# A selective-scan kernel: the first B row broadcast straight from SBUF, and the column projections two to four periods later

**Trace summary.** How to read it: one execution, slowest core, us unless ns; L and a number is a source line. 1 busy time by engine, 2 the same in 40 slices (tenths; PEclk the granted TensorE clock), 3 DMA queues, 4 the chain that set the end, 5 groups by cost and what they waited for, 6 DMA issues and landing times.

```text
span 660.0 us, 7590 instructions; the slowest of 8 cores (654.4 to 660.0 us)
## 1 busy us (share of the span) xinstructions
PE 547.1 (83%) x2611; PEld 288.2 (44%) x2611; DVE 534.5 (81%) x566; ACT 490.5 (74%) x873; POOL 379.1 (57%) x188
## 2 busy tenths in 40 slices
PE   8988687768787898878776878799898998888986
PEld 3543343334342344334343434235697643433463
DVE  3788999999999577999999999954542655889745
ACT  5888879788984589887978898532366655999952
POOL 2799989699888167998989988903142000000000
PEclk9978888888889997888888888997799799989999
DMA  8156767966642005474472643100000120000000
GB/s 233 28 142 170 197 158 164 196 143 159 124 109 50 0 16 129 119 172 126 111 183 77 168 117 112 46 0 1 0 1 1 49 113 0 1 1 1 1 1 8
DMA packets 18325, 56.53 MB, mean 86 GB/s; under 512 B 3272, under 2 KB 5960, under 8 KB 18160
## 3 DMA queue, kind: packets, MB, share of 16 engines
q1 hardware_dynamic: 18288, 56.06, 34.5%
HBM read 45.40 MB, written 1.21 MB: 71 GB/s over the span
## 4 chain that ended last, share of the span: by engine, by line
ACT 40%; PE 38%; DVE 14%; issue 5%; POOL 3%; DVEq 0%; POOLq 0%; ACTq 0%
ACT fourth L789 18%; DVE prod L1138 7%; PE P_m L1578 5%; PE P_b L1578 5%; PE P_y L1462 4%; ACT P_b L811 4%; ACT P_m L811 3%; PE P_y L1828 2%; ACT spare L811 2%; ACT delta L1011 2%; PE P_b L1532 2%; ACT soft L1011 2%; PE P_c L1462 2%; ACT spare L1011 2%; ACT fourth L1011 2%
## 5 line engine op out<-in xcount | busy, mean ns | idle before, releaser
L789 ACT ACTIVATE fourth<-padded,b_turned 128x128 f32<-128x128 f32 x464 | 143.3, 388 | 11.4 <-PE P_b L1578 11.4
L605 POOL TENSOR_TENSOR prod<-prod,spare 128x1024 f32<-128x1024 f32 x44 | 103.1, 2365 | 12.8 <-DVE prod L1138 12.8
L1578 PE MATMUL P_m<-shared_weights,fourth 128*128 128x128 f32 x256 | 46.4, 339 | 61.7 <-ACT fourth L789 61.7
L1138 DVE TENSOR_TENSOR_SCAN prod<-spare,P_m 128x1024 f32<-128x1024 f32 x32 | 73.0, 2282 | 8.9 <-ACT spare L811 5.6
L1462 PE MATMUL P_y<-state,shared_weights 128*64 128x512 f32 x288 | 74.0, 631 | 4.8 <-DVE state L1148 4.4
L1578 PEld LDWEIGHTS P_m<-shared_weights,fourth 128*128 128x128 f32 x256 | 37.2, 175 | 90.6 <-ACT fourth L789 85.8
L1138 DVE TENSOR_TENSOR_SCAN state<-P_m,fourth 128x1024 f32<-128x1024 f32 x32 | 72.6, 2268 | 4.6 <-issue 3.2
L1138 DVE TENSOR_TENSOR_SCAN prod<-spare,P_b 128x1024 f32<-128x1024 f32 x32 | 72.4, 2262 | 0.7 <-PE P_b L1578 0.7
L1138 DVE TENSOR_TENSOR_SCAN state<-P_b,nrm 128x1024 f32<-128x1024 f32 x32 | 72.5, 2267 | 0.0
L1148 DVE TENSOR_TENSOR state<-state,P_c 128x1024 f32<-128x1024 f32 x60 | 69.8, 1206 | 0.4 <-PE P_c L1462 0.4
L1462 PE MATMUL P_y<-prod,shared_weights 128*64 128x512 f32 x288 | 68.8, 595 | 0.0
(11 more groups left out here) (353 smaller groups left out, 1083.9 us busy)
## 6 DMA issues: line engine op xcount, KB each, us to landing
spare<-bc_store SPq DMA_DIRECT2D x88, 256.0 KB, 4.3
fourth<-bc_store SPq DMA_DIRECT2D x44, 256.0 KB, 4.4
soft<-soft SPq DMA_DIRECT2D x18, 256.0 KB, 5.5
shared_weights<-in_shared_w SPq DMA_DIRECT2D x15, 239.5 KB, 6.2
lqhk<-delta SPq DMA_DIRECT2D x12, 256.0 KB, 5.5
delta<-gate_store SPq DMA_DIRECT2D x4, 512.0 KB, 7.0
delta<-delta SPq DMA_DIRECT2D x6, 256.0 KB, 6.8
delta<-in_pick_w SPq DMA_DIRECT2D x1, 1024.0 KB, 11.0
```

The lines of the kernel that those rows point to most:

```text
L605: last = nc.gpsimd.tensor_tensor(place(pair, dh), place(pair, dh), slots[load % 3], ALU.mult)
L789: last = nc.scalar.activation(to, du, ACT.Identity, scale=b_turned[:, kk // 2, n:n + 1])
L1138: nc.vector.tensor_tensor_scan(place(pair, dh)[:, back], decay[:, back], drive[:, back], 0.0, ALU.mult, ALU.add).then_inc(scanned.sem, 1)
L1578: last = nc.tensor.transpose((P_m, P_b)[dh][:, b * 128:b * 128 + 128], turned_drive[:, dh, b * 128:b * 128 + 128], sw("ident"))
```

**Old kernel.**

- time, median of 3 runs: 662.26 us (659.55 to 662.54)
- profiled execution, its own time: 663.07 us
- its span, slowest core (3): 660.0 us
- spans of the eight cores: 654.4 to 660.0 us
- busy: TensorE, VectorE, ScalarE, GpSimd: 547.1, 534.5, 490.5, 379.1 us
- VectorE scans: 128, of 2.26 to 2.28 us in the mean

**Reference program.**

```python
x_row = xc.reshape(B, D_INNER, L)                      # D_INNER 128, L 1024
x_col = jnp.transpose(xc, (0, 1, 3, 2)).reshape(B, D_INNER, L)
xs = jnp.stack([x_row, x_col, x_row[..., ::-1], x_col[..., ::-1]], axis=1)
x_dbl = jnp.einsum('bkdl,kcd->bkcl', xs, x_proj_w)
dts, Bs, Cs = jnp.split(x_dbl, [DT_RANK, DT_RANK + D_STATE], axis=2)   # 4, 16, 16 rows
dts = jnp.einsum('bkrl,kdr->bkdl', dts, dt_proj_w)
delta = jax.nn.softplus(dts + dt_proj_b[None, :, :, None])
def step(h, inp):                                      # along L
    ut, dt, bt, ct = inp
    dA = jnp.exp(dt[..., None] * A)
    h = dA * h + dt[..., None] * bt[:, :, None, :] * ut[..., None]
    y = jnp.sum(h * ct[:, :, None, :], axis=-1)
    return (h, y)
```

**Patch.** For the first B row (pair 1) two DMAs read rows of `bc_rows` in SBUF, each row 64 times out of one partition, as soon as they are copied there, ahead of the store to DRAM; all other rows come from DRAM as before, the first C row being the one that now waits for the store. The copy of the row projections into `parts` goes from ScalarE to VectorE. The decay of pair 2's second half goes behind the Softplus block. The column projections are made twice in place of once, in the periods of pairs 2 and 6 (before: 0), so that each of the two ScalarE copies from `P_c` has its own product; the copies, the store, the GpSimd part and the transposed B columns follow two to six pairs later than before.

```diff
+HIGH_AT, ROWS_AT = 2, 6
...
-        proj_mm, part_row, part_col = flag("proj_mm", 2), flag("part_row"), flag("part_col")
+        proj_mm, part_row, part_col = flag("proj_mm", 3), flag("part_row"), flag("part_col")
...
-                    if (kind, j) in (("B", 1), ("B", 2 * MS + 1)):
+                    if (kind, j) in (("C", 0), ("B", 2 * MS + 1)):
                         sp.wait_ge(bc_written.sem, bc_written.at(t, 16 * (kk // 2 + 1)))
...
+                def first_rows():
+
+                    sp.wait_ge(bc_copied.sem, bc_copied.at(t, 1))
+                    if t:
+                        sp.wait_ge(*used(t * LOADS - 3))
+                    for q, rows in enumerate((lower, upper)):
+                        row = bc_rows[q * MS + 1:q * MS + 2, :]
+                        sp.dma_start(slots[t * LOADS % 3][rows], row.unsqueeze(1).broadcast_to([1, DH, L])).then_inc(
+                            slot_in[t * LOADS % 3].sem, 16)
...
+                first_rows()
                 store_rows(0)
                 for i in range(LOADS):
-                    load_rows(i)
+                    if i:
+                        load_rows(i)
...
-                    if i == 7:
+                    if i == ROWS_AT + 7:
                         store_rows(1)
...
-                    if j == 2:
-                        pool.wait_ge(drive_out.sem, drive_out.at(t, 6))
+                    if j == ROWS_AT + 2:
+                        pool.wait_ge(drive_out.sem, drive_out.at(t, 4 + j))
                         second_part(1)
...
                 decay_of(0, 0)
-                act.wait_ge(proj_mm.sem, proj_mm.at(t, 1))
-                nc.scalar.copy(parts[0:64, 0, :], P_b[0:64]).then_inc(part_row.sem, 1)
                 decay_of(0, 1)
...
                 decay_of(1, 1)
-                decay_of(2, 1)
                 nc.scalar.preload_act_table_set("softplus")
...
                 nc.scalar.preload_act_table_set("natural_log_exp_and_others")
+                decay_of(2, 1)
                 for j in TURNED[1:]:
...
-                    late = j in (4, MS + 2, 2 * MS + 2)
-                    if j == 4:
+                    late = j in (2, 4, MS + 2, 2 * MS + 2)
+                    if j == ROWS_AT + 4:
                         take_b(1)
...
                     decay_of(j + 1, 0)
-                    if j == 2:
+                    if j == HIGH_AT + 2:
+                        act.wait_ge(proj_mm.sem, proj_mm.at(t, 2))
+                        nc.scalar.copy(parts[0:64, 1, :], P_c[0:64]).then_inc(part_col.sem, 1)
+                    if j == ROWS_AT + 2:
+                        act.wait_ge(bc_written.sem, bc_written.at(t, 16))
+                        act.wait_ge(part_two.sem, part_two.at(t, 1))
                         act.wait_ge(proj_mm.sem, proj_mm.at(t))
-                        nc.scalar.copy(parts[0:64, 1, :], P_c[0:64]).then_inc(part_col.sem, 1)
-                    if j == 2:
-                        decay_of(j + 1, 1)
+                        nc.scalar.copy(bc_rows[:], P_c[64:128]).then_inc(bc_copied.sem, 1)
...
-                    if j != 2:
-                        decay_of(j + 1, 1)
-                    if j == 2:
-                        act.wait_ge(bc_written.sem, bc_written.at(t, 16))
-                        act.wait_ge(part_two.sem, part_two.at(t, 1))
-                        nc.scalar.copy(bc_rows[:], P_c[64:128]).then_inc(bc_copied.sem, 1)
+                    decay_of(j + 1, 1)
...
                 scale_late(0)
+                nc.vector.tensor_copy(parts[0:64, 0, :], P_b[0:64]).then_inc(part_row.sem, 1)
...
+                    if j in (HIGH_AT, ROWS_AT):
+                        product(P_c, lw(t, "xproj", 128, 128), u_col[:]).then_inc(proj_mm.sem, 1)
                     if j == 0:
-                        product(P_c, lw(t, "xproj", 128, 128), u_col[:]).then_inc(proj_mm.sem, 1)
                         pe.wait_ge(delta_out.sem, delta_out.at(t))
-                    if j == 2:
+                    if j == ROWS_AT + 2:
                         turn_rows()
...
-                    if j == 0:
+                    if j == HIGH_AT:
                         pe.wait_ge(part_col.sem, part_col.at(t))
+                    if j == ROWS_AT:
                         pe.wait_ge(bc_copied.sem, bc_copied.at(t))
-                    if j == 2:
+                    if j == ROWS_AT + 2:
                         pe.wait_ge(b_out.sem, b_out.at(t))
```

**Outcome.** Run time went up by 3.2%.

The changed kernel takes 682.67 us (median, 680.14 to 683.60) against 661.62 us for the kernel before on the same chip: a ratio of 1.032, 95% interval 1.030 to 1.034. It is 21 us slower.

The account below looks back on a forecast made before the run. The prediction took VectorE as pacemaker: the first B row 8.2 us later, less closed gaps of 3.0 and about 1 us, leaves +4.2 us a layer, +8.4 us in all. It forecast 671 us, range 654 to 684.

Parts of the forecast that it names:

- The row out of one partition is served slowly and GpSimd's first product starts 8.2 us later: First B row, each layer: reads from one partition end at 45.3 us, GpSimd's first product 8.2 us later than 37.04 us.
- the middle of its bounds, 17 us: First B row's landing: 17 us from 28.3 us, between DRAM pace (product 1 us sooner) and 29 us for both halves.
- the 18 GB/s of one engine's share: Slow bound for the first B row: one partition served at 18 GB/s, 256 KB in 15 us, both halves 29 us.
- VectorE's copy fits into its idle time: Before VectorE's first scan: the copy taken over costs about 1.23 us and fits into 1.59 us idle.
- Less 4 us a layer of closed waits: VectorE's early scans, each layer: gaps of 1.73 and 1.29 us close, -3.0 us, and smaller ones, about 1 us.
- the forecast 8.4 us: Whole kernel, both layers: the net loss, +4.2 us a layer, +8.4 us in all.
- The strongest way to the other side, 655 us, if the row lands at the DRAM loads' pace: Early VectorE gaps: single-partition reads run at DRAM loads' pace, every gap closes, 3.5 us a layer, giving 655 us.

**Why the prediction was wrong: waits that close did not stay closed.**

**The main cause.** The change is 21 us slower (682.67 against 661.62 us, ratio 1.032) because the first B row is read 64 times out of one SBUF partition. With the row loaded from DRAM again and everything else of the change kept, the kernel took 663.11 us (ratio 1.0025, interval 1.0008 to 1.0042). With 64 partitions read once each in its place (other rows than B's, so that only its time counts), same bytes, same place in the queue, it took 660.16 us. With the row alone put into the kernel before it took 684.45 us. Which partitions are read decides: with four neighbouring partitions read 16 times each it took 688.57 us, with four partitions four apart, also read 16 times each, 662.87 us.

**"The row out of one partition is served slowly and GpSimd's first product starts 8.2 us later": right, in mechanism and nearly in size.** The prediction put the landing in the middle of its bounds, 17 us. The second half landed 17.1 us after issue on core 3, GpSimd's first product started 9.5 us later, and VectorE's first odd scan 9.5 us later in layer 0 and 8.2 us in layer 1. 512 KB in 17.1 us are 31 GB/s, between the 18 GB/s of one engine's share that the prediction took as a lower bound and the DRAM loads' pace (256 KB in 5.2 us, 50 GB/s). That the middle of two bounds came so close is in part luck: no row of the kernel before showed such a read. The Trainium skill, page SBUF — State Buffer, section "Door 1: The DMA port swizzle", gives 27.6 GB/s for a 1 MiB transfer on partitions 0 to 3, one port. An estimate from that page is 9.5 us for a half and 19 us for both if they go one after the other; the trace, with 10.9 and 17.1 us, agrees roughly.

**"VectorE's copy fits into its idle time": right.** Its wait before the first scan fell from 1.59 to 0.47 us, and the second scan of pair 0 starts within 0.01 us of where it did.

**"Less 4 us a layer of closed waits" (two waits of VectorE, 3.0 us, that giving ScalarE less to do would close, and 1 us of smaller ones): this step failed.** On core 3 VectorE's lateness does fall from 9.53 us at pair 1 to 6.06 us at pair 4, the two waits of 1.73 and 1.29 us included. But it is 12.24 us when layer 1 starts. So what follows pair 1 came to +2.7 us in layer 0 (12.24 less 9.53) and, in layer 1, to about +0.7 us (21.13 less 12.24 less 8.23 for its first odd pair), where -4 us each were forecast. These 11.4 us, and 1.3 us in layer 0's first wait, are what separates the forecast 8.4 us from 21.1. Four things went wrong in that step:

- Layer 0's waits were counted for both layers. In layer 1 of the kernel before, core 3 has no wait before pair 2 and 1.29 us before pair 4 (pairs 1, 2 and 4 below), so of the 3.0 us only 1.3 could close there. From pair 1 to pair 4 its lateness fell by 1.46 us (20.47 to 19.01).

```profile
256.94 2.29 DVE L1138 TENSOR_TENSOR_SCAN state<-P_m,fourth 128x1024 f32<-128x1024 f32 x1 [3.22 <-issue]
...
263.70 2.28 DVE L1138 TENSOR_TENSOR_SCAN prod<-spare,P_m 128x1024 f32<-128x1024 f32 x1
...
276.13 2.29 DVE L1138 TENSOR_TENSOR_SCAN prod<-spare,P_m 128x1024 f32<-128x1024 f32 x1 [1.29 <-ACT spare L811]
```

- The gain was counted beside the loss, but the loss takes it anyway. Put alone into the kernel before, the row closes the same two waits (lateness 9.67 us at pair 1, 6.81 us at pair 4), since ScalarE and TensorE get ahead while VectorE stands. Without the late row, ScalarE's relief closed the wait before pair 4, but 1.49 us stayed before pair 2.
- The moved projection (one period later for the first product, three for the second) makes waits of its own. It takes 2.1 us on TensorE in the period of pair 2 (2.7 us in that of pair 6), ahead of sums that must have read the tile which the next odd pair's scan writes. In the changed kernel VectorE, on core 3, waits 0.81 us before pair 5 and 1.21 us before pair 9 for these sums. With the row from DRAM, so with nothing late, it waits 1.94 and 1.82 us there. That is nearly as much as the change closes in layer 0: all waits before its scans add up to 6.3 us there and to 6.7 us in the kernel before, and the rest of the change alone gains nothing (1.0025). With the sums put ahead of the projection these waits went, and the waits for ScalarE behind the projection cost more (671.51 us).
- A late GpSimd stays late. On core 3 its first product starts 9.5 us later than before, and the product that started at 113.55 us starts 13.0 us later (126.51 us; 2.6 us later with the row from DRAM), while VectorE is 8.05 us late there: GpSimd works without a gap from 98.4 to 135.9 us and does not catch up. SyncE's queue sends the copies that the next directions need in between its waits for GpSimd's products, so the copy of `delta` goes out at 129.68 us in place of 116.65. From 86 to 152 us the waits on core 3 (us in total, times, longest) show it; on this core neither the kernel before nor the run with the row from DRAM has a wait of ScalarE for a DMA there:

```profile
ACT spare L824 <- DMA delta<-delta: 5.3, 2, 4.1
DVE state L1148 <- POOL nrm L601: 2.3, 2, 1.8
DVE prod L1148 <- ACT spare L824: 1.9, 1, 1.9
```

With the row alone in the kernel before, ScalarE's wait for the same copies is there too (5.4 us), so it needs no moved projection. How the later waits at the changes of direction split between the two is not settled: on some cores the wait at pair 17 also stands with the row from DRAM.

**"The strongest way to the other side, 655 us, if the row lands at the DRAM loads' pace": would not have been reached either.** With a row landing in 3.3 us the kernel took 660.16 us, 0.26% faster. That lies 3 us below the run with the row from DRAM (663.11 us), and how much of this is the row is not shown: in the profiled executions TensorE's mean granted clock on core 3, in stretches of 15 us from 45 to 90 us, was 0.71 to 0.79 with the row from DRAM and 0.84 to 1.00 with the row early.

**What to carry to other kernels.**

Before a row is broadcast out of SBUF, ask how many partitions the DMA reads and whether they are neighbours, not only how many bytes it moves or whether the round trip to DRAM is saved: 64 reads of one partition took 10.9 us for the first 256 KB, and the same amount out of 64 partitions 3.3 us. Before a gain is counted for every layer, look for the wait in each of them. A wait that another engine covers is not a gain to be added to the sum: follow the work that is moved to its new place, see which reader of a buffer stands behind it in that engine's order, and count the wait that it makes there. And when one engine is made late, look for the transfers whose issue waits for it; the delay comes back where they are next needed.

**What the runs showed of the hardware.**

- Two DMAs of 256 KB, each reading one 4 KB row of one partition 64 times, landed 10.9 and 17.1 us after issue on core 3, and the store queued behind them after 17.4 us (2.9 us with the row from DRAM). The same two DMAs out of 64 partitions landed in 3.3 us at the median.
- Four neighbouring partitions read 16 times each were no faster than one (688.57 against 682.67 us); four partitions four apart were nearly as good as 64 (662.87 against 660.16 us). From issue to GpSimd's first product, which waits for both halves, it took 22.0 us with neighbours and 8.6 us with partitions four apart (one execution each).
